# A fusion network on one core: the mixing stage's input projection in 64-row halves over three feature groups, phases interleaved, bias folded into the weights

## The diff under test

The 192 features are held as three groups of 64: `xa` has two of them on its upper and lower 64 partitions, and `xb` the third, with even batch rows on the upper and odd ones on the lower partitions. A product takes three matmuls of 64 rows where it took two of 96 or 97. The two batch rows of a pair go through three phases of eight matmuls, each phase alternating upper and lower rows into the pair's two banks, and each waiting for the phase before of the same pair; phases of three pairs are interleaved. Six banks hold X units; a pair is read by ScalarE and VectorE, one batch row each. The T transposes are made in two 64-row halves with 64 moving columns, eight or seven tokens to a unit instead of four or three, and both engines read one half of each unit. There are three store buffers of eight tokens instead of four of four. The states' PSUM tile shares a bank with X. `gamma` is multiplied into `W_in` on GpSimd while the weights are prepared. The last normalised feature is minus the sum of the others, so its weight column is subtracted from the others, its value is set to 1, and the bias takes its column. The schedule is written out from lists, and the increments by `hold` are gone.

```diff
-                sp.dma_start(gam[:], io["L0_attn_gamma"].rearrange("(k p) -> p k", p=HD)).then_inc(p_in, 16)
+                sp.dma_start(bcol[:], io["L0_attn_b_in"].rearrange("(k p) -> p k", p=128)).then_inc(p_in, 16)
+            sp.dma_start(gam[:], io["L0_attn_gamma"].partition_broadcast(128)).then_inc(p_in, 16)
             sp.dma_start(win_row[:, :, :], io["L0_attn_W_in"].rearrange("(k p) d -> p k d", p=128)).then_inc(p_in, 16)
-            sp.dma_start(wi[HD:HD + 1, 1, :], io["L0_attn_b_in"].unsqueeze(0)).then_inc(p_in, 16)
...
+            pool.wait_ge(iot, IOTA)
+            pool.wait_ge(p_in, 80)
+            pool.tensor_tensor(win_row[:], win_row[:], gam[:, :].unsqueeze(1).to_broadcast([128, KO, D]), ALU.mult
+                               ).then_inc(iot, 1)
+            pool.wait_ge(iot, IOTA + 1)
+            pool.tensor_tensor(win_row[:, :, 0:D - 1], win_row[:, :, 0:D - 1],
+                               win_row[:, :, D - 1:D].to_broadcast([128, KO, D - 1]), ALU.subtract).then_inc(iot, 1)
+            pool.wait_ge(iot, IOTA + 2)
+            pool.tensor_copy(win_row[:, :, D - 1], bcol[:, :]).then_inc(iot, 1)
+            pool.wait_ge(iot, FIXED)
...
-                act.activation(wi[0:HD, k, :], ph[k][0:HD, 0:E], ACT.Identity, scale=gam[:, k:k + 1]).then_inc(p_taken, 1)
+                if k == 0:
+                    act.activation(wi[:, 0, :], ph[0][:, 0:E], ACT.Copy).then_inc(p_taken, 1)
+                else:
+                    act.activation(wi[0:KR, 1, :], ph[1][0:KR, 0:E], ACT.Copy)
+                    act.activation(wi[KR:128, 1, :], ph[1][0:KR, 0:E], ACT.Copy).then_inc(p_taken, 1)
...
-            pe.wait_ge(p_in, 80)
+            pe.wait_ge(iot, FIXED)
             for k in range(2):
-                for m in range(3):
-                    t = pe.transpose(ph[k][0:HD, m * 128:(m + 1) * 128], win_row[:, m, k * HD:(k + 1) * HD], ident[:])
+                for m in range(KO):
+                    t = pe.transpose(ph[k][0:KT - k * KR, m * 128:(m + 1) * 128], halves(win_row[:, m, :], k), ident[:])
                 t.then_inc(p_turned, 1)
...
+def halves(row, f):
+
+    return row[:, 0:KT] if f == 0 else row[:, KT:D]
...
-        def columns(m, j, f):
+        def columns(m, j, h):
             t = first_token(m, j)
-            return xn[0:HD, f, :, HALO:HALO + LP].rearrange("p b (c t) -> p b c t", c=NCHUNK)[:, :, :, t:t + count(m, j)]
-
-        def turned_tokens(m, j, f):
-            return pz[j][m % 2][f][:, 0:count(m, j), :].rearrange("p i (b c) -> p b c i", c=NCHUNK)
+            x = xa[:, :, HALO:HALO + LP] if h is None else xb[h * KR:(h + 1) * KR, :, HALO:HALO + LP]
+            return x.rearrange("p b (c t) -> p b c t", c=NCHUNK)[:, :, :, t:t + count(m, j)]
+
+        def turned_tokens(m, j, h):
+            if h is None:
+                return pz[j][m % 2][0][:, 0:count(m, j), :].rearrange("p i (b c) -> p b c i", c=NCHUNK)
+            return pz[j][m % 2][1][0:KR, 0:count(m, j), :].rearrange(
+                "p i (b h c) -> p h b c i", h=2, c=NCHUNK)[:, h]
...
-            pool.memset(xn[0:HD, :, :, 0:HALO], 0.0).then_inc(ones, 1)
-            pool.wait_ge(ones, 1)
-            pool.memset(xn[HD:HD + 1, 1, :, HALO:], 1.0).then_inc(ones, 1)
-            pool.memset(xn[HD:HD + 1, 1, :, 0:HALO], 0.0).then_inc(ones, 1)
-            pool.wait_ge(ones, 3)
+            for j in range(2):
+                for k in range(2):
+                    pool.memset(z[j][k][:, :, D - 1], 1.0).then_inc(ones, 1)
+            pool.memset(xa[:, :, 0:HALO], 0.0).then_inc(ones, 1)
+            pool.memset(xb[:, :, 0:HALO], 0.0).then_inc(ones, 1)
+            pool.wait_ge(ones, 6)
...
             def take(m):
-                for f in range(2):
-                    dve.wait_ge(turned[1], 2 * m + f + 1)
-                    dve.tensor_copy(columns(m, 1, f), turned_tokens(m, 1, f)).then_inc(taken[1], 1)
+                dve.wait_ge(turned[1], 2 * m + 1)
+                dve.tensor_copy(columns(m, 1, None), turned_tokens(m, 1, None)).then_inc(taken[1], 1)
+                dve.wait_ge(turned[1], 2 * m + 2)
+                dve.tensor_copy(columns(m, 1, 0), turned_tokens(m, 1, 0))
+                dve.tensor_copy(columns(m, 1, 1), turned_tokens(m, 1, 1)).then_inc(taken[1], 1)
...
-                        t = pe.transpose(pz[j][m % 2][f][:, i, :], z[j][m % 2][:, i, f * HD:(f + 1) * HD], keep["ident"][:])
+                        t = pe.transpose(pz[j][m % 2][f][0:KT - f * KR, i, :], halves(z[j][m % 2][:, i, :], f), keep["ident"][:])
...
-XU = CB // 4
 IU = EB // 4
-TU = [4] * 10 + [3] * 14
-UNITS = XU + IU + len(TU)
-XHEAD = 8
-NYT = 4
-
-
-def unit_order(last):
-
-    order = [("I", n) for n in range(IU)]
-    if last:
-        return order + [("T", n) for n in range(len(TU))]
-    order += [("X", n) for n in range(XHEAD)]
-    for n in range(len(TU)):
-        order += [("T", n), ("X", XHEAD + n)]
-    assert len(order) == UNITS and XHEAD + len(TU) == XU
-    return order
-
-
-def mix(nc, io, dr, keep, xn):
+NPAIR = B // 2
+PHASES = 3
+TU = [8] * 5 + [7] * 6
+REACH_STEP, TURN_STEP = 2, 5
+NYT = 3
+
+
+def pair_phases(step):
+
+    return [(step - 2, 2), (step - 1, 1), (step, 0)]
+
+
+def section(k):
+
+    out = []
+    if k >= 0:
+        out += [("I", n) for n in range(IU)]
+    for step in range(NPAIR + 2):
+        if k + 1 < NBLK:
+            out += [("X", m, ph) for m, ph in pair_phases(step) if 0 <= m < NPAIR]
+        if k >= 0 and step == REACH_STEP:
+            out += [("R",)]
+        if k >= 0 and 0 <= step - TURN_STEP < len(TU):
+            out += [("T", step - TURN_STEP)]
+    return out
...
-        yt = [sb(f"yt{j}", [EB, 4, CB]) for j in range(NYT)]
-        pa = [bank(nc, ctx, f"pa{j}", [128, 4, 128]) for j in range(4)]
-        pst = bank(nc, ctx, "pst", [128, B, NCHUNK])
-        pb = [bank(nc, ctx, f"pb{j}", [128, 4, Q]) for j in range(2)]
+        yt = [sb(f"yt{j}", [EB, TU[0], CB]) for j in range(NYT)]
+        pa = [bank(nc, ctx, f"pa{j}", [128, 512]) for j in range(6)]
+        pb = [bank(nc, ctx, f"pb{j}", [128, 512]) for j in range(2)]
+        pst = pa[4][:, 0:CB].rearrange("s (b c) -> s b c", c=NCHUNK)
...
+
+        def read_unit(eng, copy, who, k, e):
+
+            eng.wait_ge(unit, DONE[k, e[0], e[1]])
+            if e[0] == "X":
+                p = pa[2 * (e[1] % 3) + who]
+                n = 2 * e[1] + who
...
                      p[:, :, Q:GPW]).then_inc(s_ok[who], 1)
                 copy(y[:, :, 4 * n:4 * n + 4], p[:, :, 0:Q].rearrange("c e q -> c q e")).then_inc(free[who], 1)
             else:
-                q = n % NYT
-
-                eng.wait_ge(stored[q], 16 * (k * (len(TU) // NYT) + n // NYT + 1))
-                hold(eng, tick if who == 0 else tick_d)
-                copy(yt[q][:, 0:TU[n], :], p[0:EB, 0:TU[n], :]).then_inc(free[who], 1)
+                n = e[1]
+                m = turn_number(k, n)
+                p = turn_banks(k, n)[who]
+                if m >= NYT:
+                    eng.wait_ge(stored[m % NYT], 16 * (m // NYT))
+                copy(yt[m % NYT][:, 0:TU[n], who * KR:(who + 1) * KR],
+                     p[0:EB, 0:TU[n] * KR].rearrange("e (t c) -> e t c", c=KR)).then_inc(free[who], 1)
...
-            def input_unit(k, before, m, n):
-                p = bank(before, m)[0:W, :, :].rearrange("w a b -> w (a b)")
-                for i in range(4):
-                    b, c = divmod(4 * n + i, NCHUNK)
-                    for f in range(2):
-                        rows = HD + f
-                        mm = pe.matmul(p[:, i * EB:(i + 1) * EB], xn[0:rows, f, b, c * Q:c * Q + W],
-                                       keep["wi"][0:rows, f, bass.ds(k * EB, EB)],
-                                       start=(f == 0), stop=(f == 1))
-                mm.then_inc(unit, 1)
+            def product(h, f, k, m, u, c, start):
+                r = slice(h * KR, (h + 1) * KR)
+                b = 2 * m + u
+                src = xa[r, b, c * Q:c * Q + W] if f < 2 else xb[r, m, c * Q:c * Q + W]
+                return pe.matmul(pa[2 * (m % 3) + u][0:W, c * EB:(c + 1) * EB], src,
+                                 wi[r, f // 2, k * EB:(k + 1) * EB], start=start, stop=(f == 2),
+                                 skip_group_check=True)
+
+            def input_phase(k, m, ph):
+                if ph:
+                    pe.wait_ge(phase, PHASE_DONE[k, m, ph - 1])
+                else:
+                    for who in range(2):
+                        if m >= 3:
+                            pe.wait_ge(free[who], EVICTED[k - 1, "X", m - 3])
+                        elif k:
+                            pe.wait_ge(free[who], EVICTED[k - 1, "I", IU - 1])
+                    if k and m == 2:
+                        pe.wait_ge(h_ok, k * NG)
+                for c in range(NCHUNK):
+                    top, bottom = ((0, 0, 1, 1), (0, 1, 1, 0), (2, 0, 2, 1))[ph][0:2], \
+                        ((0, 0, 1, 1), (0, 1, 1, 0), (2, 0, 2, 1))[ph][2:4]
```

(153 more changed lines are left out.)

168 lines of the change are left out of this document (67 added, 101 removed).

## What the kernel has to compute

```python
def _L0_attn_ref(x, gamma, W_in, b_in, conv_w, A, Bp, C, W_out, b_out):
    residual = x
    rms = jnp.linalg.norm(x, axis=-1, keepdims=True) * x.shape[-1] ** (-0.5)
    xn = gamma * (x / (rms + EPS))
    xp = xn @ W_in.T + b_in                 # 192 features -> 384 channels
    xpad = jnp.pad(xp, ((0, 0), (3, 0), (0, 0)))
    xc = sum(xpad[:, k:k + L_, :] * conv_w[:, k] for k in range(4))
    def step(h, xt):                        # 16 states per channel
        h = sigA * h + sigB * xt[:, :, None]
        return (h, jnp.einsum('ben,en->be', h, sigC))
    h0 = jnp.zeros((B_, E, D_STATE))
    _, ys = jax.lax.scan(step, h0, jnp.swapaxes(xc, 0, 1))
    return jnp.swapaxes(ys, 0, 1) @ W_out.T + b_out + residual

h = h + _L0_attn_ref(_layernorm(h), ...)    # this layernorm has no scale and no shift
h = h + _L0_ffn_ref(_layernorm(h), ...)     # 8 experts, one per token
```

## Baseline

| what | us |
|---|---|
| median of three runs (1326.09 to 1331.13) | 1328.32 |
| the profiled execution, its own time | 1330.29 |
| its span in the trace | 1328.6 |
| TensorE busy with matmuls in the span | 1121.4 (84%) |
| TensorE weight loads, overlapping them | 1063.3 (80%) |
| VectorE busy | 761.6 (57%) |
| ScalarE busy | 672.7 (51%) |
| GpSimd busy | 372.4 (28%) |
| first and last start of the X matmuls (line 1496) | 385.3 and 699.9 |
| first and last start of the T transposes (line 1556) | 478.8 and 757.9 |

### Its profile

How to read it: one execution, slowest core, us unless ns; L and a number is a source line. 1 busy time by engine, 2 the same in 40 slices (tenths; PEclk the granted TensorE clock), 3 DMA queues, 4 the chain that set the end, 5 groups by cost and what they waited for, 6 DMA issues and landing times. The chain is left out here.

```text
span 1328.6 us, 33041 instructions
## 1 busy us (share of the span) xinstructions
PE 1121.4 (84%) x11491; PEld 1063.3 (80%) x11491; DVE 761.6 (57%) x2354; ACT 672.7 (51%) x1523; POOL 372.4 (28%) x358
## 2 busy tenths in 40 slices
PE   1398995368379999999999679998399999999998
PEld 1398995235269899899898479998399999999998
DVE  3277977874652633634536437777455555555554
ACT  3265662246462423333233236665377777777775
POOL 6777200000200300301203004556322333333332
PEclk9698998676699999999999879998599999999999
DMA  8766511202610423334234488995211111111110
GB/s 208 179 94 140 133 38 41 55 0 81 268 29 1 102 69 96 79 88 98 61 101 94 123 247 276 295 297 164 75 46 52 51 45 49 53 50 50 50 51 20
DMA packets 166922, 134.51 MB, mean 101 GB/s; under 512 B 78101, under 2 KB 156044, under 8 KB 165488
## 3 DMA queue, kind: packets, MB, share of 16 engines
q1 hardware_dynamic: 152800, 112.22, 31.3%
q0 software_dynamic: 10384, 17.49, 4.3%
q10 hardware_dynamic: 3600, 3.01, 0.9%
HBM read 89.97 MB, written 43.53 MB: 100 GB/s over the span
## 5 line engine op out<-in xcount | busy, mean ns | idle before, releaser
L2227 PE MATMUL ph<-zt,wc 64*128 64x128 f32 x3204 | 198.1, 274 | 1.6 <-ACT ht L2128 1.1
L2219 PE MATMUL py<-w2c,ht 64*128 64x192 f32 x2136 | 195.8, 327 | 1.0 <-DVE yb L2169 1.0
L2227 PEld LDWEIGHTS ph<-zt,wc 64*128 64x128 f32 x3204 | 194.8, 190 | 2.0 <-ACT zt L2122 2.0
L1496 PE MATMUL pa<-wi,xn 96*85 96x96 f32 (+1 forms) x2048 | 185.5, 246 | 2.5 <-POOL mc L1348 2.5
L2107 POOL DMA_INDIRECT out_dram<-ob,xr x89 | 109.4, 1230 | 271.9 <-DVE ob L2173 267.8
L2128 ACT ACTIVATE ht<-ph,wc 128x128 f32<-128x128 f32 x534 | 157.9, 381 | 50.5 <-PE ph L2227 50.5
L1496 PEld LDWEIGHTS pa<-wi,xn 96*85 96x85 f32 (+1 forms) x2048 | 180.4, 155 | 3.4 <-POOL mc L1348 2.8
L2219 PEld LDWEIGHTS py<-w2c,ht 64*128 64x128 f32 x2136 | 174.8, 188 | 1.3 <-issue 1.3
L348 PE MATMUL ps_y<-wg,xt 128*112 128x192 f32 x672 | 126.4, 341 | 29.2 <-DVE yg L438 28.9
L1359 POOL TENSOR_TENSOR bd<-rr,mc 128x656 f32<-128x656 f32 x48 | 61.5, 1282 | 289.8 <-PE pb L1514 171.2
L1370 DVE COPY x<-pa 85x384 f32<-85x384 f32 x100 | 55.4, 554 | 145.2 <-PE pa L1496 145.2
(11 more groups left out here) (315 smaller groups left out, 1799.2 us busy)
## 6 DMA issues: line engine op xcount, KB each, us to landing
y<-yd SPq DMA_DIRECT2D x41, 384.0 KB, 5.2
gp<-kd SPq DMA_DIRECT2D x48, 246.0 KB, 2.8
xr<-xs SPq DMA_DIRECT2D x89, 98.0 KB, 1.9
yd<-yt SPq DMA_DIRECT2D x56, 144.0 KB, 1.9
hb<-h SPq DMA_DIRECT2D x41, 192.0 KB, 5.4
yd<-yt SPq DMA_DIRECT2D x40, 192.0 KB, 2.1
xg<-in_x SPq DMA_DIRECT2D x48, 112.0 KB
xg<-in_x SPq DMA_DIRECT2D x16, 294.0 KB
```

The costliest lines, as they stand in the source:

```text
L1496: mm = pe.matmul(p[:, i * EB:(i + 1) * EB], xn[0:rows, f, b, c * Q:c * Q + W], keep["wi"][0:rows, f, bass.ds(k * EB, EB)], start=(f == 0), ...
L2219: m = pe.matmul(py[h][:], ht[i % NB][r, k, :], w2c[i % 2][r, k, :], start=(k == 0), stop=(k == FC - 1))
L2227: return pe.matmul(ph[c % 4][:, c // 4, :], wc[i % NB][r, f:f + 128], zt[i % NB][r, part, :], start=start, stop=stop, skip_group_check=True)
```

## Expected

The prediction took TensorE to bound the kernel where the change acts. It summed 1328.3 - 43 (projection) - 13 (transposes) + 6 (added costs) = 1278 us, range 1266 to 1294.

## Measured

Faster: a run takes 4.1% less time than it did.

The changed kernel takes 1273.90 us (median of four runs, 1273.69 to 1277.32) against 1329.72 us (four runs, 1326.09 to 1333.08): 55.8 us less, a ratio of 0.9587 with a 95% interval from 0.9555 to 0.9618. The forecast was 1278 us. The profiled execution is the slowest of the four, 1277.32 us, with a span of 1275.6 us.

What follows compares the result with a forecast made beforehand.

Steps and rivals of the forecast that it cites:

- The projection, 43 us forecast: All four X sections: half-row records at 41.9 ns per 96 columns take the projection from 172 to 129 us, 43 less.
- The transposes, 13 us forecast: T in the three sections bound by TensorE: a token goes from 110 to about 56 ns, 246 tokens, 13 us less.
- The waits between phases, 2.5 us forecast: X sections: other pairs' phases cover waits except at a section's first and last pair, about 0.3 us each, 2.5 added.
- 2 us in the normalising stage: Normalising stage: a 512-element read of the second group becomes two of 256, 180 ns more, eleven times, 2 us added.
- 0.5 us for preparing the weights: Weight preparation: the changed preparation may add 0.5 us.
- What was credited with nothing: Last block's 82 tokens of T transposes: no gain, because reads and stores set the pace there.
- the late start: Start of X: beginning only after all I units are read may cost another 1 us.
- The strongest way to slower: Projection: halves do not overlap, records cost 83.8 ns, projection 257 us, kernel about 1415; slower by over 0.5% had 0.04.
- the forecast's own 6 us of added costs: Whole kernel: the 6 us added in the sum for phase waits, X's start, split reads and weight preparation.

## Looking back

### Why the prediction was right, and which terms it mis-sized

**The main cause.** The kernel became 55.8 us faster almost wholly because the input projection and the transposes back, in whose sections TensorE is busy nearly all of the time, were made in matmuls on 64 rows that alternate between the two halves of the array and run two at a time. A float32 projection record over 96 columns costs 41.3 ns in such a pair, against 83.8 ns on the full array; the 192 features in three groups of 64 in place of two of 96 make 1.5 times as many records, so three quarters of the time. The four sections in which the projection runs (the first without transposes, the other three with them) went from 211.7 to 157.9 us, 53.8 less. With all projection matmuls on the same half the kernel took 1473.9 us instead of 1273.9, and a section that takes 41.0 us took 72.55 at full clock (31.5 more, where 768 records at half the pace give 32): it is the pairing, not the smaller matmul, that pays. The Trainium skill, in TensorEngine Tiling (Array Packing), Key Properties, states that different tiles can load weights and multiply in parallel; these numbers agree.

**The projection, 43 us forecast.** The forecast took the price of a half-row record from the expert stage of the same kernel. The first section has no transposes in it and went from 45.40 to 34.83 us, 10.6 less, where about 10 was expected, a quarter of 43 less 0.6 for waits that nothing covers. Right.

**The transposes, 13 us forecast.** Each of the other three sections lost 14.4 us, 3.8 more than the first, so 11.5 in all, and a token went from 110 to 55 ns. Right for the change as it stands. As a part taken alone it is worth more: with full transposes beside the half-row projection the kernel took 20.9 us more, of which 13 is columns and the rest, some 0.27 us per unit of eight tokens, stands where TensorE goes from half-row to full-row work and back (no run takes this change of kind away by itself). The forecast's sum needed no such term, because the kernel before had only full-row and the changed one has only half-row work where projection and transposes alternate.

**The waits between phases, 2.5 us forecast.** The forecast was that a pair's phase waits for the one before it, that two phases of other pairs cover this wait, and that about 0.3 us is left at the ends of a section. At the ends it measured 0.26 us (from start to start of two phases 0.92 us instead of 0.66). With the three phases in direct succession the kernel took 1312.0 us, 38.1 more, so the interleaving does carry what the forecast put on it. Another 1 us was added because the projection of a block starts only after all units of the stage before it are read. It did not appear: the three I sections ahead of such starts took 103.9 us together, and 104.1 before.

**The terms that were mis-sized.** The forecast added 2 us in the normalising stage, for reads that are split in two, and 0.5 us for preparing the weights; the two stages grew by 3.3 and 2.7 us in the profiled executions. The first was worked out from durations: two reads of 256 elements at 415 ns for one of 512 at 650 ns. But consecutive reads overlap. From start to start a 512-element read takes 0.53 us (half of the 1.07 of two) and the two of 256 elements 0.39 and 0.44, so a step pays 0.30 us for the split and not 0.18; ten steps went from about 2.82 to 3.16 us each. The second term left out that GpSimd's two operations hold up VectorE, by how much depends on what they meet: with the same operations in them, five kernels took from 52.2 to 54.6 us for the stage (51.7 before). With both operations and one of the two reads left out the kernel took 9.3 us less: 2.7 in this stage, 6.0 in the normalising stage, where a whole read went and not only what the split had added, and 1.5 in the first section, which had a higher granted clock in its first 5 us (1.00 against 0.66). So both costs are on the path.

**What was credited with nothing.** The last block's transposes were to bring nothing, as reads and stores set the pace there. They do, and the stretch from its first transpose to the first load of the next stage still went from 22.3 to 19.0 us, while the stores got larger. The issues of stores, and the first load behind them, before and after:

```profile
743.30 18.00 SPq L1330 DMA_DIRECT2D yd<-yt  x24
763.65 0.41 SPq L1701 DMA_DIRECT2D y<-yd  x1
```

```profile
692.20 14.40 SPq L1401 DMA_DIRECT2D yd<-yt  x11
709.74 0.41 SPq L1777 DMA_DIRECT2D y<-yd  x1
```

The same 96 x 82 x 128 x 4 bytes = 4.03 MB leave in 24 stores over 18.0 us (224 GB/s) and in 11 over 14.4 us (280 GB/s). The kernel with full transposes but the new units and buffers took 14.1 us for its stores and 19.4 for the stretch, so it is not the shape of the transposes. That three buffers of eight tokens keep more in flight than four of four is argued and not tried, and up to 0.5 us lies ahead of the first store, 2.0 us behind the first transpose before and 1.5 after, where the granted clock was 0.50 before and 1.00 after. From the load to the next stage's first product it is 9.4 us instead of 10.8. There TensorE waits for a load (`b1row`) that landed 6.0 us after its issue instead of 7.4; why it landed sooner is open.

**A gain that was not seen.** The row of ones for the bias was made by GpSimd in one partition with 10,496 elements, 8.85 us, and VectorE's first statistics of the normalising stage were caught in it (VectorE, then GpSimd, before):

```profile
343.45 2.45 DVE L1135 TENSOR_SCALAR mu<-mu 128x16 f32<-128x16 f32 x1
343.53 2.38 DVE L1136 TENSOR_SCALAR vv<-vv 128x16 f32<-128x16 f32 x1
...
345.96 0.18 DVE L1138 SCALAR_TENSOR_TENSOR vv<-df,vv 128x16 f32<-128x16 f32 x1
```

```profile
337.01 8.85 POOL L1115 MEMSET xn<- 1x10496 f32 x1
```

Operations that take 0.17 us ended only when the fill did, 2.3 us later. With the bias in the weights the fill is gone, and the stage in which these lines stand, from the text's first two-layer product to the normalising stage, lost 2.0 us. The price is paid in the text stage, where two new GpSimd operations on the weights hold up VectorE in the same way (VectorE, then GpSimd, after):

```profile
248.36 0.69 DVE L726 TENSOR_TENSOR mo<-sel,va 128x512 f32<-128x512 f32 x1
248.96 1.89 DVE L727 TENSOR_TENSOR mo<-sel,tlv 128x512 f32<-128x512 f32 x1
250.77 1.11 DVE L728 COPY mo<-va 128x8 f32<-128x8 f32 x1
```

```profile
248.41 1.89 POOL L686 TENSOR_TENSOR win_row<-win_row,gam 128x576 f32<-128x576 f32 x1 [8.43 <-DMA wout_row<-in_L_attn_W_out]
250.38 1.47 POOL L689 TENSOR_TENSOR win_row<-win_row 128x573 f32<-128x573 f32 x1
```

VectorE's multiplication takes 1.89 us instead of 0.69 and its small copy 1.11 instead of 0.17. With the two operations left out the distance between the groups of TensorE matmuls that wait for them went from 6.99 back to 4.84 us. So folding the bias in moved a cost of about 2 us from one stage to another. The Trainium skill, in GPSIMD Engine Reference, Key points, says that GpSimd shares its SBUF interfaces with VectorE and that they contend where VectorE has two inputs in SBUF or runs in a mode that uses two ports; the multiplication is of the first kind, and the trace agrees.

**The sum.** In the profiled executions: -53.8 us in the four sections with projection (forecast -52.5, with the waits and the late start), +4.0 from the text stage to the end of the normalising stage (+2.5), -4.7 from the last transposes to the next stage (0), -1.4 in the last I section, where the kernel before had a lower granted clock at its end, and +3.0 in all other stages, of which 2.4 are in the projection with routing, whose code did not change. These executions are 53.0 us apart in their spans and the medians 55.8; the profiled one of the changed kernel is the slowest of its four, and the 2.8 us between are not assigned to a stage. Against the forecast's 50, the end of `mix` is the largest term that was missing.

**The strongest way to slower** was that the halves would not overlap, at 257 us for the projection and 1415 us for the kernel. (That sum has the 85 us more for the projection, but not the forecast's own 6 us of added costs; with them it is about 1419.) They overlap. With all projection matmuls on one half, so that nothing could overlap, the sections at full clock took 31.5 us more each, as that price says, and the first one 89.2 us more, as its clock was 0.50 from end to end.

### What to carry to other kernels

Where float32 matmuls of fewer than 128 rows bound a stage, cutting the contraction into pieces of 64 rows and alternating the halves matmul by matmul buys back the rows that stood empty (here 96 of 128 were used, and the projection took three quarters of its time); the price of a record is best read from a stage of the same kernel that already does it. Two accumulation chains that swap banks need other pairs' phases between their own (38 of the 56 us hang on that), and the transposes in between should be half-row as well. Costs of reads are to be taken from start to start, and a GpSimd operation can hold up VectorE: two of 1.89 and 1.47 us lengthened the text stage by about 2 us.

### What the hardware did that was not expected

**Matmuls of one half pass queued ones of the other.** With all projection matmuls on the upper rows, the first transposes behind them (`pb`, of which every second one is on the lower rows) start ahead of projection records that the program has before them:

```profile
578.43 0.26 PE L1592 MATMUL pb<-ident,y 64*96 64x64 f32 x1
578.51 0.24 PE L1535 MATMUL pa<-wi,xa 64*85 64x96 f32 x1
578.53 0.24 PE L1592 MATMUL pb<-ident,y 64*96 64x64 f32 x1
578.59 0.24 PE L1535 MATMUL pa<-wi,xa 64*85 64x96 f32 x1
```

With the halves in blocks of four it was about three records on each side, and that kept the loss at 37 us where strict order would have cost 100 and more, by the estimate made ahead of that run. The Trainium skill, in TensorE: Matmul & The Clock Gate, Part 3: Packing small matmuls — row/col tiling, says that matmuls start and end in program order; across the halves of the array these traces differ from it in the order of the starts, and the measurement decides. The ends of matmuls are modelled in these traces, so they show nothing of the order of the ends; a kernel is on the safe side with a semaphore increment from each half, as this one has.

**One half alone did not bring the clock back.** With all projection matmuls on the upper rows, TensorE was busy for 122.88 of 123.00 us of the first section and the granted clock stayed at 0.50, the level of 1.2 GHz. In the 6 us ahead it was 1.00, with TensorE busy for 2.8 of them, and it fell within the section's first 4 us (mean 0.53). With alternating halves it also stood at 0.50 early in this section (392 to 394 us), but it was 0.96 in the next 2 us and 1.00 in the 29 us behind, 0.95 over the section. With the upper rows alone it came back only in the full-row I section behind, which ran at half pace for some 12 us (mean 0.84), and it then stayed at 1.00 through whole sections of upper-row projection. Each of the four I sections begins behind such work: the first and the third show 0.84 and 0.83, the second and the fourth 1.00. Two executions of that kernel agree in time (1471.1 and 1476.7 us), but the clock is known from one of them, on one chip, and what sets it is not shown.
